# Decoder layer on one core: the output bias as a two-row matmul, and the mixing's first batch spread over the attention's last five steps

## The chip, the cores and the metric

The kernel runs on one core of a Trainium2 chip. The metric is the device time of one execution in microseconds (us); lower is better. Everything is float32; most large products are written as three single-pass matmuls on a high and a low part of each operand ("f32r" splits), so each product needs a "high" copy (ScalarE, ACT) and a "low" subtraction (VectorE, DVE, or GpSimd, POOL) of its operands.

## What is computed

A decoder layer on x (4 batches x 512 rows x 512):

```python
x = x + attn(layernorm(x))          # latent attention, 16 heads of 128, output bias W_O_b
x = x + mix(layernorm(x), ctx)      # below, "the mixing"
x = x + moe(layernorm(x))           # 8 experts, 2 of them per row, and a shared one

# the last lines of attn
attn = einsum('bhqk,bkhd->bqhd', softmax(scores), v).reshape(b, s, H * D)
output = attn @ W_O_w.T + W_O_b

# mix
query = ctx @ Wq.T + bq ; key = ctx @ Wk.T + bk
attention = softmax(einsum('bnd,bmd->bnm', query, key))
x_m = einsum('bln,bmn->blm', normed_x, attention)
```

## The kernel before

The program has four stages, one after the other: projections (to about 118 us), the attention (to about 875 us), the mixing (to about 1010 us) and the experts. All engines' queues are written out by hand; waits are semaphores with constants.

**The attention** has 64 units (`UNITS`), one for each of 16 heads and 4 batches, in software-pipelined steps u = -2 to 68 (`END`= 69). Step u runs, on each engine's queue, the quarters s = 0 to 3 of: the scores of unit u+1 and their softmax, the moves of unit u (`regroup<-probs`, 16 DMAs, four of them issued by POOL), the 32x32 transposes (`block_t<-regroup`, DVE) and the high and low parts (`pT`, ACT and POOL) of unit u-1, the product with the values (`bank<-pT,ckv`, PE) of unit u-2, and the scaling and split of the result (`mix_f` on DVE, `mixT` high on ACT, low on POOL) of unit u-3. `block_t` and `mix_f` are single buffers: the next transposes wait for `pt_low`, the next `mix_f` for `mixT_low`. Two units make a visit; each visit's output product (`bank<-n_sb,mixT`, six matmuls per tile of 128 rows) is added to `resid` by DVE (L1093), two tiles a step. The four visits of batches 0 to 3 in the last lap (steps 60 to 68) finish `resid`.

**The output bias** is a row that must be added to all 16 tiles of `resid`. In step 56 PE sums `ob_sum` over the partitions with a matrix of ones and DVE copies it to `ob_row` (128 equal rows). Behind each of the 16 last adds, POOL adds `ob_row` to the tile (L692). Only then may the mixing's statistics of the tile be taken (`obias_added`).

**The mixing** of a batch needs: its context split (`ctxT`), query and key (`project`, 12 matmuls, into `qk3`), scores and softmax (`score`, `invert`), the turned probabilities (`turn`, `pT3`), statistics of `resid` (`stats3`, `var3`, and `inverse_std` on POOL), centred rows (`center3`, `xn3`), turned rows (`rows3`, `xnT3`), then `mix` and `add`. `mixing()` writes one order for all engines; the work of batch b+1 is laid beside `mix` of batch b. Batch 0 has nothing to lie beside: before the loop it stands in `laps(..., {UNITS + 1: ..., UNITS + 2: ..., UNITS + 3: ...})`, which puts the weights' and context's split, `project(0)`, and the first scores with `stats3(0)` in front of steps 65, 66 and 67, and in the head of `mixing()`: `context(1)`, `center3(0, ...)`, `rows3(0, ...)`, the other scores, `invert`, `turn`, `stats3(1)`, `var3(1)`. `center3` (L989) is one `tensor_scalar` per tile. `split_bank` gives PE the two banks in which turned or projected data waits for ACT and DVE: 2 and 3. Bank 3 is also that of the value products of even units.

The tiles of the mixing lie over those of the attention (`late` over `latents` and `mid`), so what may start when also hangs on the homes.

## Time and profile before

| | us |
|---|---|
| median of 3 runs | 1506.69 (1505.41 to 1508.74) |
| the profiled execution | 1510.17 |
| its span | 1508.5 |

| stretch of the span, us | PE busy | POOL busy | DVE busy | PE's granted clock |
|---|---|---|---|---|
| 118 to 822, attention up to the last scores | 672.56 of 704 | 531.86 | 522.55 | 0.99 |
| 822 to 895, its end and the mixing's first batch | 47.49 of 73 | 45.73 | 43.90 | 0.83 |
| 895 to 1010, the mixing | 98.60 of 115 | 18.14 | 79.36 | 0.93 |
| 1010 to 1508, the experts | 472.72 of 498 | 154.39 | 200.52 | 0.98 |

Read it so: outside 822 to 895 the tensor engine is busy for over 85 of each 100 us; in those 73 us it stands for 25 us and has, while it works, less than the full clock.

### The profile page before, as it was taken

Reading aid. Unit: us, or ns where it says so; the run is one execution under the profiler, and the core shown is the slowest. Engines: PE = TensorE matmul, PEld = TensorE weight load, DVE = VectorE, ACT = ScalarE, POOL = GpSimd, SP = SyncE. Lnnn points to the kernel's source line nnn. Section 1 sums busy time; section 2 is a strip of 40 time slices with the busy share of each in tenths; the row PEclk is TensorE's granted clock in tenths of the full one; section 3 lists DMA queues with packets and bytes.
Section 4 is the critical chain, followed back from the end, with each engine's and each line's share of the span. In section 5 each row is a group of like instructions: output and inputs, shape, how many; then the busy total and the mean of one; then the engine's idle time right before and its main releaser. Section 6 shows DMA issues by size and latency. Waiting matters only on the chain.

```text
span 1508.5 us, 23970 instructions
## 1 busy us (share of the span) xinstructions
PE 1376.2 (91%) x6662; PEld 1139.3 (76%) x6663; DVE 904.7 (60%) x1631; ACT 667.2 (44%) x1426; POOL 765.1 (51%) x807
## 2 busy tenths in 40 slices
PE   4977989999999999999999667988999999999996
PEld 3755768777677776868777446777998888889995
DVE  5636767677777777777777577656433233232554
ACT  2335555465554655646555235423223445444221
POOL 1116768777786877868779731030732222421432
PEclk9999999999999999999999879989999999999999
DMA  4237867767777667777675200021633333352453
GB/s 171 100 126 223 236 192 227 230 201 225 217 211 231 207 204 236 213 221 213 201 205 146 51 14 1 1 88 70 239 119 121 133 134 134 133 182 79 152 160 111
DMA packets 120607, 239.76 MB, mean 159 GB/s; under 512 B 33041, under 2 KB 33041, under 8 KB 119154
## 3 DMA queue, kind: packets, MB, share of 16 engines
q1 hardware_dynamic: 72674, 105.34, 22.8%
q0 software_dynamic: 30272, 106.59, 22.7%
q10 hardware_dynamic: 17616, 27.28, 5.9%
q8 instruction: 22, 0.36, 0.1%
q14 instruction: 23, 0.19, 0.0%
HBM read 120.49 MB, written 43.12 MB: 108 GB/s over the span
## 4 chain that ended last, share of the span: by engine, by line
PE 24%; DMA 8%; DVE 6%; POOL 6%; ACT 5%; issue 4%; ACTq 1%; SPq 0%; DVEq 0%; POOLq 0%
PE bank L299 7%; PE bank L301 6%; PE bank L300 6%; DMA picked<-sorted_rows,choice_row 4%; DMA rows<-sorted_rows 3%; POOL pT L660 2%; PE bank L1546 1%; ACT ew L773 1%; DVE xn L989 1%; PE bank L1510 1%; PE bank L1563 1%; POOL resid L692 1%; POOL picked L763 1%; DVE xnT L1004 1%; DMA regroup<-probs 1%
## 5 line engine op out<-in xcount | busy, mean ns | idle before, releaser
L660 POOL TENSOR_TENSOR pT<-block_t,pT 128x512 fp32r<-128x512 f32 x256 | 328.0, 1291 | 116.3 <-ACT pT L773 115.6
L827 ACT ACTIVATE probs<-bank,negmax 128x512 f32<-128x512 f32 x256 | 175.8, 687 | 324.1 <-DVE negmax L1074 260.5
L1062 DVE STREAM_TRANSPOSE block_t<-regroup 128x512 f32<-128x512 f32 x256 | 178.9, 699 | 41.4 <-DMA regroup<-probs 38.4
L299 PE MATMUL bank<-ew,xT 128*128 128x352 f32 (+1 forms) x544 | 181.9, 334 | 1.8 <-DVE xT L1004 1.5
L1074 DVE TENSOR_REDUCE negmax<-bank 128x1 f32<-128x512 f32 x256 | 173.1, 676 | 7.8 <-PE bank L301 7.0
L301 PE MATMUL bank<-ew,xT 128*128 128x352 f32 (+1 forms) x544 | 176.0, 324 | 0.0
L300 PE MATMUL bank<-ew,xT 128*128 128x352 f32 (+1 forms) x544 | 175.8, 323 | 0.0
L722 POOL TENSOR_TENSOR ew<-ew_raw,ew 128x1408 f32 (+5 forms) x29 | 65.4, 2278 | 192.5 <-ACT ew L773 192.5
L773 ACT ACTIVATE pT<-block_t 128x512 fp32r<-128x512 f32 x256 | 158.7, 621 | 5.8 <-PE bank L301 3.1
L464 POOL DMA_DIRECT2D regroup<-probs x256 | 127.2, 503 | 29.9 <-ACT probs L827 25.4
L299 PE MATMUL bank<-ckvT,qT 128*128 128x512 f32 x256 | 107.6, 421 | 35.4 <-ACT probs L827 24.4
L299 PE MATMUL bank<-pT,ckv 128*128 128x512 f32 x256 | 110.1, 430 | 10.7 <-POOL pT L660 10.7
L1093 DVE TENSOR_TENSOR resid<-resid,bank 128x512 f32<-128x512 f32 x128 | 85.5, 668 | 52.7 <-PE bank L301 52.5
L1291 DVE TENSOR_TENSOR hid<-silu_g,bank 128x352 f32<-128x352 f32 x68 | 35.4, 520 | 133.3 <-ACT silu_g L923 133.3
L682 POOL TENSOR_TENSOR mixT<-mix_f,mixT 128x512 fp32r<-128x512 f32 x64 | 82.6, 1291 | 59.8 <-ACT mixT L773 59.6
L1007 DVE SCALAR_TENSOR_TENSOR qT<-bank,qb_now,qT 128x512 fp32r<-128x512 f32 x64 | 48.0, 751 | 105.5 <-ACT qT L845 105.5
L299 PE MATMUL bank<-n_sb,mixT 128*128 (+1 forms) x256 | 104.0, 406 | 7.4 <-POOL mixT L682 6.0
L299 PEld LDWEIGHTS bank<-ew,xT 128*128 128x128 f32 x544 | 102.8, 189 | 4.2 <-DVE xT L1004 2.3
L300 PEld LDWEIGHTS bank<-ew,xT 128*128 128x128 f32 x544 | 103.2, 190 | 0.0
L301 PEld LDWEIGHTS bank<-ew,xT 128*128 128x128 f32 x544 | 102.7, 189 | 0.0
L301 PE MATMUL bank<-n_sb,mixT 128*128 (+1 forms) x256 | 102.4, 400 | 0.0
L300 PE MATMUL bank<-n_sb,mixT 128*128 (+1 forms) x256 | 102.2, 399 | 0.0
(201 smaller groups left out, 3207.5 us busy)
## 6 DMA issues: line engine op xcount, KB each, us to landing
cqT<-cq_latents POOLq DMA_DIRECT2D x30, 1536.0 KB, 9.4
regroup<-probs SPq DMA_DIRECT2D x512, 64.0 KB, 3.1
regroup<-probs ACTq DMA_DIRECT2D x256, 64.0 KB, 3.1
regroup<-probs POOLq DMA_DIRECT2D x256, 64.0 KB, 2.7
inv_row<-inverse_sums SPq DMA_DIRECT2D x64, 256.0 KB, 3.8
sorted_rows<-zero_rows SPq DMA_DIRECT2D x56, 256.0 KB, 4.7
ew_raw<-gate_up_w POOLq DMA_DIRECT2D x10, 1408.0 KB, 6.1
rows<-sorted_rows SPq DMA_DIRECT2D x36, 256.0 KB, 2.6
```

The source lines that it names most:

```text
L299: pe.matmul(acc, lhs[1], rhs[0], start=first, stop=False)
L300: pe.matmul(acc, lhs[0], rhs[1], start=False, stop=False)
L301: return pe.matmul(acc, lhs[0], rhs[0], start=False, stop=final)
L464: eng.dma_start(regroup[32 * a:32 * a + 32, slot, g], probs[32 * g:32 * g + 32, slot, a]).then_inc(done[slot], 16)
L660: pool.tensor_tensor(pT[:, 1, j, :], block_t[:, j], f32(pT[:, 0, j, :]), ALU.subtract).then_inc(pt_low, 1)
L682: pool.tensor_tensor(mixT[:, x // 2 % 2, x % 2, 1, :], mix_f[:], f32(mixT[:, x // 2 % 2, x % 2, 0, :]), ALU.subtract).then_inc(mixT_low, 1)
L722: op = pool.tensor_tensor(ew[0:rws, pos % 2, 1, c0:c1], ew_raw[0:rws, c0:c1], f32(ew[0:rws, pos % 2, 0, c0:c1]), ALU.subtract)
L773: return act.activation(dst, src, ACT.Copy, scale=scale)
L827: act.activation(probs[:, (u + 1) % 2, :, s, :], bank[s % 2][:].rearrange("p (a k) -> p a k", a=G), ACT.Exp, bias=negmax[:, n % 8:n % 8 + ...
L1062: dve.transpose(block_t[:, j].rearrange("p (b r) -> p b r", r=32), regroup[:, w % 2].rearrange("p g t (j k) -> p (g t) j k", j=QT)[:, :, j ...
L1074: dve.tensor_reduce(negmax[:, n % 8:n % 8 + 1], bank[s % 2][:], AX.X, ALU.max, negate=True).then_inc(negmax_ready, 1)
L1093: dve.tensor_tensor(resid[:, t, :], resid[:, t, :], bank[6 + m % 2][:], ALU.add).then_inc(out_added, 1)
```

## The change

- The bias: `ob_row` and POOL's 16 adds go. DVE writes the summed bias as two rows, its high part and its remainder (`ob_pair`, in step 56); each of the 16 last output products starts with one more matmul of two rows (ones times `ob_pair`), so PE adds the bias. `stats3` waits for DVE's own add (`out_added`).
- The order: a function `opening(u, ...)` lays the first batch of the mixing (and `stats3(1)`, `var3(1)`, two `center3(1, ...)`) in front of the steps 64 to 68. The head of `mixing()` is gone.
- The split of `qkw` into its low part moves from DVE to POOL, in front of step 64, and `ctx_low(0)` from step 65 to 64.
- The split banks are 2 and 4, the turned rows for the router use bank 3; `xn3`, `xnT3` and `pT3` have other homes.

```diff
-        ob_ones = pack[:, 0:P]
-        ob_row = pack[:, P:P + D]
+        ob_ones = sb("ob_ones", [P, P], F32R, biases)
+        ob_high = sb("ob_high", [P, D], F32R, biases)[0:2, :]
+        ob_pair = sb("ob_pair", [P, D], F32R, biases)[0:2, :]
...
+        def opening(u, weights, context, project, score, invert, turn, stats3, var3, std3, center3, rows3):
+            if u == UNITS:
+                weights()
+                for s in range(QT):
+                    stats3(0, s)
+                var3(0)
+            if u == UNITS + 1:
+                std3(0)
+                project(0)
+                for s in range(QT):
+                    center3(0, s)
+            if u == UNITS + 2:
+                for s in range(2):
+                    score(0, s)
+                for s in range(2):
+                    rows3(0, s)
+                context(1)
+            if u == UNITS + 3:
+                for s in range(2):
+                    invert(0, s)
+                for s in range(2, QT):
+                    score(0, s)
+                for s in range(2, QT):
+                    rows3(0, s)
+                for s in range(QT):
+                    stats3(1, s)
+                var3(1)
+            if u == UNITS + 4:
+                std3(1)
+                for s in range(2, QT):
+                    invert(0, s)
+                for s in range(QT):
+                    turn(0, s)
+                for s in range(2):
+                    center3(1, s)
...
-            context(1)
-            for s in range(QT):
-                center3(0, s)
-            invert(0, 0)
-            invert(0, 1)
-            for s in range(QT):
-                rows3(0, s)
-                if s < 2:
-                    score(0, 2 + s)
-            for s in range(2, QT):
-                invert(0, s)
-            for s in range(QT):
-                turn(0, s)
-                stats3(1, s)
-            var3(1)
...
-                    for s in range(0 if b == 0 else 2, QT):
+                    for s in range(2, QT):
                         center3(b + 1, s)
...
-            return bank[2 + n % 2]
+            return bank[2 + 2 * (n % 2)]
...
-                    if outs_of(u, s) and outs_of(u, s)[0] >= (LAPS - 1) * B and u >= UNITS - LAP:
-                        bb, i = outs_of(u, s)
-                        t = QT * (bb % B) + i
-                        pool.wait_ge(ob_ready, 1)
-                        pool.wait_ge(out_added, QT * bb + i + 1)
-                        pool.tensor_tensor(resid[:, t, :], resid[:, t, :], ob_row, ALU.add).then_inc(obias_added, 1)
...
+            def mixing_weights():
+                pool.wait_ge(mixw_high, 1)
+                pool.tensor_tensor(qkw[:, 1], qkw_raw[:], f32(qkw[:, 0]), ALU.subtract).then_inc(mixw_high, 1)
+                ctx_low(0)
...
-                        dve.memset(ob_ones, 1.0).then_inc(ob_spread, 1)
+                        dve.wait_ge(vec_step, own(dve.memset(f32(ob_ones[:]), 1.0)))
+                        dve.tensor_copy(ob_ones[:], f32(ob_ones[:])).then_inc(ob_spread, 1)
...
-                        dve.tensor_copy(ob_row, bank[2][:]).then_inc(ob_ready, 1)
+                        dve.wait_ge(vec_step, own(dve.tensor_copy(ob_high, bank[2][0:2, :])))
+                        dve.wait_ge(vec_step, own(dve.tensor_tensor(ob_pair, bank[2][0:2, :], f32(ob_high), ALU.subtract)))
+                        dve.tensor_copy(ob_pair[0:1, :], f32(ob_high[0:1, :])).then_inc(ob_ready, 1)
...
-                dve.wait_ge(obias_added, QT * b + s + 1)
+                dve.wait_ge(out_added, QT * ((LAPS - 1) * B + b) + s + 1)
...
+                        if with_bias:
+                            pe.wait_ge(ob_ready, 1)
+                            pe.matmul(bank[6 + m % 2][:], ob_ones[0:2, :], ob_pair, start=True, stop=False)
...
-                    pe.wait_ge(mix_scaled, UNITS - 1)
+                    pe.wait_ge(q_low, UNITS)
```

POOL's queue, from its moves of unit 63 (step 63) to the last `mixT`. Before:

```order
L660 TENSOR_TENSOR pT<-block_t,pT 128x512 [waits pt_high] x2
L692 TENSOR_TENSOR resid<-resid,pack 128x512 [waits out_added,ob_ready]
L660 TENSOR_TENSOR pT<-block_t,pT 128x512 [waits pt_high]
L682 TENSOR_TENSOR mixT<-mix_f,mixT 128x512 [waits mixT_high]
L660 TENSOR_TENSOR pT<-block_t,pT 128x512 [waits pt_high]
L692 TENSOR_TENSOR resid<-resid,pack 128x512 [waits out_added,ob_ready]
L660 TENSOR_TENSOR pT<-block_t,pT 128x512 [waits pt_high] x2
L692 TENSOR_TENSOR resid<-resid,pack 128x512 [waits out_added,ob_ready]
L704 TENSOR_TENSOR ctxT<-ctx_raw,ctxT 128x1024 [waits ctx_high]
L660 TENSOR_TENSOR pT<-block_t,pT 128x512 [waits pt_high]
L682 TENSOR_TENSOR mixT<-mix_f,mixT 128x512 [waits mixT_high]
```

and now:

```order
L689 TENSOR_TENSOR pT<-block_t,pT 128x512 [waits pt_high] x3
L737 TENSOR_TENSOR qkw<-qkw_raw,qkw 128x512 [waits mixw_high]
L726 TENSOR_TENSOR ctxT<-ctx_raw,ctxT 128x1024 [waits ctx_high]
L689 TENSOR_TENSOR pT<-block_t,pT 128x512 [waits pt_high]
L711 TENSOR_TENSOR mixT<-mix_f,mixT 128x512 [waits mixT_high]
L689 TENSOR_TENSOR pT<-block_t,pT 128x512 [waits pt_high] x3
L665 TENSOR_TENSOR rstd<-vareps,neg_half 128x4 [waits var_ready]
L689 TENSOR_TENSOR pT<-block_t,pT 128x512 [waits pt_high]
L711 TENSOR_TENSOR mixT<-mix_f,mixT 128x512 [waits mixT_high]
L726 TENSOR_TENSOR ctxT<-ctx_raw,ctxT 128x1024 [waits ctx_high]
L711 TENSOR_TENSOR mixT<-mix_f,mixT 128x512 [waits mixT_high]
```

The bias adds are out of the queue; the splits of `qkw` and `ctxT`, the first inverse deviation and the second context stand between the attention's own instructions.

DVE's queue around its last two `mix_f` (units 62 and 63, steps 65 and 66). Before:

```order
L1004 SCALAR_TENSOR_TENSOR qkw<-qkw_raw,qkw 128x512 [waits mixw_high]
L1082 TENSOR_TENSOR mix_f<-bank,inv_row 128x4x4x32 [waits mixT_low,inv_loaded0,pv_product]
L1093 TENSOR_TENSOR resid<-resid,bank 128x512 [waits out_ready] x2
L1007 SCALAR_TENSOR_TENSOR qk<-bank,qkb,qk 128x512 [waits mix_high] x2
L1082 TENSOR_TENSOR mix_f<-bank,inv_row 128x4x4x32 [waits mixT_low,inv_loaded1,pv_product]
L1093 TENSOR_TENSOR resid<-resid,bank 128x512 [waits out_ready] x2
L1127 TENSOR_REDUCE negmax<-bank 128x1 [waits scores3_ready] x2
L976 BN_STATS stats<-resid 128x6 [waits obias_added] x4
```

and now:

```order
L1032 SCALAR_TENSOR_TENSOR qk<-bank,qkb,qk 128x512 [waits mix_high] x2
L1014 TENSOR_SCALAR xn<-resid,moments,rstd 128x512 [waits rstd_ready] x4
L1107 TENSOR_TENSOR mix_f<-bank,inv_row 128x4x4x32 [waits mixT_low,inv_loaded0,pv_product]
L1118 TENSOR_TENSOR resid<-resid,bank 128x512 [waits out_ready] x2
L1152 TENSOR_REDUCE negmax<-bank 128x1 [waits scores3_ready] x2
L1029 SCALAR_TENSOR_TENSOR xnT<-bank,xnT 128x4x128 [waits mix_high] x2
L1107 TENSOR_TENSOR mix_f<-bank,inv_row 128x4x4x32 [waits mixT_low,inv_loaded1,pv_product]
L1118 TENSOR_TENSOR resid<-resid,bank 128x512 [waits out_ready] x2
```

Both `mix_f` now stand behind steps of the mixing: that of unit 62 behind `project` and four `center3`, that of unit 63 behind two score maxima and two `rows3`. The statistics `stats3(0)` have moved ahead of all these rows, to step 64.

## Rows read from the trace of the kernel before

**Rows 1.** Busy time by stretch: length, each engine's busy us, clock, DMA share.
```profile
811.00:822.00 11.00, 10.48 (x44) 7.81 (x43) 9.37 (x16) 7.29 (x18) 10.98 (x12) 1.00 0.50 135
822.00:833.00 11.00, 6.40 (x24) 4.27 (x24) 5.19 (x10) 4.71 (x11) 10.98 (x13) 0.98 0.95 231
...
876.00:895.00 19.00, 8.97 (x38) 6.18 (x38) 12.59 (x20) 7.73 (x15) 4.68 (x3) 0.70 0.08 28
```

**Rows 2.** The chain that ended last, between 820 and 900: start, length, what.
```profile
849.14 2.31 POOL ctxT L704
...
876.25 5.17 DVE xn L989 x4
```

**Rows 3.** POOL in order of time: start, length, instruction, idle time before it.
```profile
822.25 1.30 POOL L682 TENSOR_TENSOR mixT<-mix_f,mixT 128x512 fp32r<-128x512 f32 x1
...
824.74 1.28 POOL L692 TENSOR_TENSOR resid<-resid,pack 128x512 f32<-128x512 f32 x1
...
829.70 1.97 POOL L464 DMA_DIRECT2D regroup<-probs  x4
...
851.42 1.25 POOL L660 TENSOR_TENSOR pT<-block_t,pT 128x512 fp32r<-128x512 f32 x1
...
854.95 1.28 POOL L682 TENSOR_TENSOR mixT<-mix_f,mixT 128x512 fp32r<-128x512 f32 x1 [2.27 <-ACT mixT L773]
...
862.62 1.26 POOL L682 TENSOR_TENSOR mixT<-mix_f,mixT 128x512 fp32r<-128x512 f32 x1 [3.81 <-ACT mixT L773]
...
873.23 1.04 POOL L636 TENSOR_TENSOR rstd<-vareps,neg_half 128x4 f32<-128x4 f32 x1 [4.21 <-DVE vareps L983]
```

**Rows 4.** PE in order of time, the same columns; L299 to L301 are the three single-pass matmuls.
```profile
814.31 0.39 PE L300 MATMUL bank<-n_sb,mixT 128*128 128x512 f32 x1
814.54 0.40 PE L301 MATMUL bank<-n_sb,mixT 128*128 128x512 f32 x1
...
820.52 0.50 PE L299 MATMUL bank<-ckvT,qT 128*128 128x512 f32 x1
...
852.73 0.62 PE L299 MATMUL bank<-pT,ckv 128*128 128x512 f32 x1 [2.97 <-POOL pT L660]
...
863.94 0.79 PE L299 MATMUL bank<-n_sb,mixT 128*128 128x512 f32 x1 [3.13 <-POOL mixT L682]
...
869.23 0.63 PE L299 MATMUL bank<-n_sb,mixT 128*128 128x512 f32 x1
...
895.28 0.76 PE L299 MATMUL bank<-ctxT,qkw 128*128 128x512 f32 x1 [0.31 <-DVE pT L1004]
```

**Rows 5.** DVE in order of time, the same columns.
```profile
845.28 7.95 DVE L1004 SCALAR_TENSOR_TENSOR qkw<-qkw_raw,qkw 128x512 fp32r<-128x512 f32 x1
...
860.84 1.04 DVE L1082 TENSOR_TENSOR mix_f<-bank,inv_row 128x512 f32<-128x512 f32 x1
...
870.07 2.46 DVE L976 BATCH_NORM_STATS2 stats<-resid 128x6 f32<-128x512 f32 x4
...
876.17 5.26 DVE L989 TENSOR_SCALAR xn<-resid,moments,rstd 128x512 f32<-128x512 f32 x4
...
889.82 0.21 DVE L1133 RECIPROCAL rowinv<-rowsum 128x1 f32<-128x1 f32 x2
...
900.65 3.98 DVE L989 TENSOR_SCALAR xn<-resid,moments,rstd 128x512 f32<-128x512 f32 x4
```

**Rows 6.** ACT in order of time, the same columns.
```profile
820.37 0.62 ACT L773 ACTIVATE mixT<-mix_f 128x512 fp32r<-128x512 f32 x1
...
884.70 0.69 ACT L884 ACTIVATE probs<-bank,negmax 128x512 f32<-128x512 f32 x1 [1.35 <-DVE negmax L1127]
...
885.37 0.59 ACT L773 ACTIVATE xnT<-bank 128x512 fp32r<-128x512 f32 x1
```

**Rows 7.** All of a line's instructions: count, shortest/median/longest ns, first and last start.
```profile
L989 DVE TENSOR_SCALAR xn<-resid,moments,rstd x48: 528/541/2612, 13.7 to 1006.9; 128x512 f32<-128x512 f32 x48
```

**Rows 8.** Groups by line and shape: count, busy us, mean ns, idle before.
```profile
L299 PE MATMUL bank<-ew,hidT 96*128 96x512 f32 x37 | 14.7, 398 | 0.0
```

More of the change, by code:

```diff
@@ L355, in decoder_kernel, with openings @@
                     lambda b, m: proj_no.update({("latent", b, m): len(proj_no) + 1}), lambda b: None, lambda j: None)
[L361 to L378 removed]
+        def opening(u, weights, context, project, score, invert, turn, stats3, var3, std3, center3, rows3):
[33 more added lines that the diff above has]
+                    center3(1, s)
+        def openings(*parts):
+            return {u: lambda u=u: opening(u, *parts) for u in range(UNITS, END)}
+        def mixing(context, project, score, invert, turn, stats3, var3, center3, rows3, mix, add, var4, center4, rows4):
             for b in range(B):
@@ L435, in decoder_kernel @@
         count_projects = lambda b: [count_mix("project")(b, i) for i in range(2)]
-        count_projects(0)
+        for u in range(UNITS, END):
+            opening(u, none, none, count_projects, none, none, count_mix("turn"), none, none, none, none, count_mix("rows3"))
         mixing(none, count_projects, none, none, count_mix("turn"), none, none,
@@ L711, in var4_pool @@
                     load_expert(0)
+            def mixing_weights():
+                pool.wait_ge(mixw_high, 1)
+                pool.tensor_tensor(qkw[:, 1], qkw_raw[:], f32(qkw[:, 0]), ALU.subtract).then_inc(mixw_high, 1)
+                ctx_low(0)
             for b in range(2):
                 pool.wait_ge(cq_spilled[b], 16 * B // 2)
-            laps(pool, iteration, {UNITS + 1: lambda: ctx_low(0), UNITS + 3: lambda: inverse_std(0)})
+            laps(pool, iteration, openings(mixing_weights, ctx_low, none, none, none, none, none, none, lambda b: inverse_std(0),
+                                           none, none))
             def expert_low(pos):
@@ L1170, in center4 @@
                 center(xn4[:, QT * b + s, :], b, s, norm_of["4", b], 1).then_inc(norm4_ready, 1)
-            def first_scores():
-                score_max(0, 0)
-                score_max(0, 1)
-                for s in range(QT):
-                    stats3(0, s)
-                var3(0)
-            laps(dve, iteration, {UNITS + 1: mixing_weights, UNITS + 2: lambda: project_low(0), UNITS + 3: first_scores})
+            laps(dve, iteration, openings(none, none, project_low, score_max, invert3, turn_low, stats3, var3, none, center3,
+                                          rows3_low))
             mixing(none, project_low, score_max, invert3, turn_low, stats3, var3, center3, rows3_low, none, add, var4,
@@ L1434, in iteration @@
                         pe.wait_ge(ob_spread, 1)
-                        pe.matmul(bank[2][:], ob_ones, ob_sum[:], start=True, stop=True).then_inc(ob_product, 1)
+                        pe.matmul(bank[2][:], f32(ob_ones[:]), ob_sum[:], start=True, stop=True).then_inc(ob_product, 1)
                     if has(v):
@@ L1447, in iteration @@
                         slot = (bb // B + lap) % 2
+                        with_bias = u >= UNITS - LAP and bb >= (LAPS - 1) * B
+                        if with_bias:
+                            pe.wait_ge(ob_ready, 1)
+                            pe.matmul(bank[6 + m % 2][:], ob_ones[0:2, :], ob_pair, start=True, stop=False)
                         for j in range(2):
                             op = mm3(pe, bank[6 + m % 2][:], both(mixT[:, bb % 2, j], slice(i * P, (i + 1) * P)),
-                                     (n_sb[:, slot, 0, j, :], n_sb[:, slot, 1, j, :]), j == 0, j == 1)
+                                     (n_sb[:, slot, 0, j, :], n_sb[:, slot, 1, j, :]), j == 0 and not with_bias, j == 1)
                         op.then_inc(out_ready, 1)
@@ L1529, in rows4 @@
                     logits((t - 1) // QT, (t - 1) % QT)
-            def first_scores():
-                scores3(0, 0)
-                scores3(0, 1)
-            laps(pe, iteration, {UNITS + 2: lambda: project3(0), UNITS + 3: first_scores})
+            laps(pe, iteration, openings(none, none, project3, scores3, none, turn3, none, none, none, none, rows3))
             pe.wait_ge(rout_loaded, 16)
```

19 lines of the change are left out of this document (8 added, 11 removed).

## The prediction, made before the run

> **What bounds the kernel now.** I read the busy time by stretch first [rows 1]. Before 822 us the tensor engine is full (10.48 of 11 us). In 822 to 833 it works 6.40 of 11 us while POOL works 10.98 of 11; in 876 to 895 it works 8.97 of 19 at a granted clock of 0.70, and POOL too has little left (4.68). So there are two different stretches to win from. The chain that ended last [rows 2] says the same: up to 853 us it runs over POOL's instructions, ctx_low among them, and after 876 over `center3` on DVE. The queues in order of time then show the hand-overs. POOL has its last part of `pT` at 851.42, then waits for `mixT` at 854.95 and 862.62 [rows 3]. PE starts the output product that needs the last `mixT` at 863.94, and `project(1)`, the first work that belongs to the mixing's loop, only at 895.28 [rows 4]. DVE explains both waits for `mixT`: the low part of `qkw` lasts 7.95 us, and the last `mix_f` starts at 860.84, behind `project(0)` [rows 5].
>
> I follow two milestones: the end of the last `mixT` (862.62 + 1.26 = 863.9) and the start of `project(1)` (895.28). Everything after `project(1)` is a chain of waits between engines with POOL and the DMAs far from full, so what is gained there should arrive at the end.
>
> **First part: POOL's run, steps 62 to 65.** The starting point hardly moves. The first `mixT` of the run waits for ACT's copy, which ends at 820.37 + 0.62 = 821.0 [rows 6]; before, POOL came to it at 822.25 [rows 3]. From there POOL has, before: 3 `mixT` and 12 `pT` at 1.25 us from start to start (18.75), the moves (1.97), six bias adds (7.5), and `ctx_low(0)` (2.3, [rows 2]): 822.25 + 30.5 = 852.8, and the trace has 851.42 + 1.25 = 852.7, so this list is the bound. Now: the same 18.75 + 1.97, `ctx_low(0)` 2.3, the low part of `qkw` 1.25 (same shape as a `pT` part) and one inverse deviation 1.04 [rows 3]: 25.3, so 846.3. The six adds save 7.5, the two new rows give back 2.3, the earlier start 1.2.
>
> The bias goes to PE: 16 matmuls of two rows. Full matmuls follow each other at 0.23 us (814.31, 814.54 [rows 4]). The trace has no matmul of two rows; the nearest has 96 rows and a mean of 398 ns, as the full ones have 390 to 400 [rows 4, 8], so I take 0.23 us each. Below nothing is excluded, since it is an instruction more; the other end is open, and is a rival below. Up to 822 us four of them lie on PE's full queue, 0.9 us, but they delay only the last scores (820.52 [rows 4]), whose moves POOL reaches at 826 in either case. They are in the counts below. In a sentence of its own: the Trainium skill, page "TensorE: Matmul & The Clock Gate", section "Why this matters for your kernels", says that a single matmul over few rows takes the time of a full one, which would leave the sum as it is; no row here shows two rows. DVE's extra instructions in step 56 (one copy, one subtraction, a short copy) are at most some 1.5 us where DVE idles 1.6 of 11 us [rows 1]; I cost them at nothing, and at 1.5 without that cover.
>
> **Second part: steps 64 to 66, the new neighbours.** The attention's own chain now has the mixing in front of it. `stats3(0)` (2.46 [rows 5], 3.0 with its variance) stands ahead of unit 63's transposes; POOL does not need those before 840, so it is hidden. POOL ends `mixT` of unit 61 at 821.0 + 12 x 1.25 + 1.97 + 2.3 = 840.3. Then PE: output product with bias, 7 matmuls. After idle times of 3 us PE ran at half clock (852.73; from 863.94 to 869.23 twelve matmuls took 5.3 us, 0.44 each [rows 4]), so 3.1: 843.4; `project(0)`, 12 x 0.23: 846.2. ACT's copies (0.7 and 0.6 [rows 6]) give the last `pT` its high part at 847.5, since `project` stands ahead of it there, and POOL its low part at 848.7: this new wait costs 2.4 of what POOL had won. DVE: `project` low 847.6, then four `center3`. They cost 2.1 alone (4 x 0.53, [rows 7]) and 5.26 beside POOL [rows 5]; here POOL has one instruction (1.25) and then waits for DVE itself, so I take 3.2: 850.8. `mix_f` of unit 62: 851.8; ACT and POOL: 853.7 (before 854.95 + 1.28 = 856.2 [rows 3]).
>
> A rule of the skill speaks against this place. The row shows that an instruction of DVE on two SBUF operands took 7.95 us while POOL ran without a gap, and that `center3` has a median of 541 ns and a longest of 2612 ns [rows 5, 7]. The Trainium skill, page "SBUF — State Buffer", section "Who interferes with whom", says that such a DVE instruction, and a two-port copy or `tensor_scalar`, shares a port pair with GpSimd as an exclusive lock, and whoever comes second is blocked for the whole instruction. The trace agrees, and more: the 7.95 us span several instructions of POOL. By the rule with one block per `center3` the four would take 4 x (0.53 + 1.25) = 7.1 us, by my count 3.2; the sum would be 3.9 us worse.
>
> Last `mixT`: PE after 846.2 has 26 matmuls (four value products, two output products), 852.2, two scores 853.6; maximum 0.7, exponential with its sum 0.9 [rows 6], two `rows3` copies 1.2, low part 0.7: 857.1. Only then DVE's `mix_f` (1.04): 858.1. ACT is ready at 858.7, but POOL has `ctx_low(1)` first (from 857.4, 2.3) and ends the last `mixT` at 861.0. Before: 863.9. **Gain so far 2.9.**
>
> **Third part: from the last `mixT` to `project(1)`.** Before: 895.3 - 863.9 = 31.4. Now the first scores, the statistics, `center3(0)` (5.26), half of `rows3` and two exponentials are behind us. What is left: 7 + 6 matmuls at 0.44, since PE has again waited 5 us: 866.7; maximum, exponential, two copies, low part, 3.5: 870.2; `stats3(1)` and variance 3.0 and two adds 1.2 on DVE ahead of the reciprocals, 0.2: 874.6. From the reciprocals at 889.82 to `project(1)` at 895.28 the turning took 5.5 [rows 4, 5]: 880.1. One output product, now behind the turning: 1.6 at full clock: 881.7. **Gain so far 13.6.** After `project(1)` only two of four `center3(1)` stand ahead of `rows3(1)`: they took 3.98 for four [rows 5], of which two unhindered ones are 1.0. **Sum 14.6.**
>
> The span would be 1508.5 - 14.6 = 1493.9, the profiled execution 1510.2 - 14.6 = 1495.6. That execution is 3.5 us above the median of 1506.7, to which the difference applies: **1492**.
>
> **The rivals.** (a) Convoy: the new neighbours eat more. `center3` takes 5.3 or 7.1 in step 65, `mixT` of unit 63 is no earlier than before (863.9), and the low clock holds to the turning (2 us more). Then `project(1)` is at about 887 and the gain 9: 1498. For it speaks that DVE, ACT and PE each have several mixing steps ahead of an attention step, and that POOL's idle times (3.81 us [rows 3]) show the chain, not the engine, to be the limit; against, that `stats3` and `center3` leave the worst place, after 870. (b) More: PE stays at full clock after 840, since its idle times shrink (the half clock cost 0.2 on some 20 matmuls, 4.2 us), and `center3` takes 2.1: 5.3 more, 1487. The clock of 0.70 in 876 to 895 [rows 1] shows what there is to recover. (c) Slower: a matmul of two rows between full ones costs PE a drain. All 16 lie on the path or just off it; from 0.23 + 14.6 / 16 = 1.14 us each the gain is gone, and at 1.5 us it would be 16 x 1.27 = 20 us worse than my sum, 1512. Only the 96-row row speaks, against it. (d) The time is given back: the change doesn't bring its gain to the end, because PE falls to half clock in the mixing's loop for some 60 of its matmuls more (60 x 0.21 = 12.6 us), now that a different step meets the idle time: 1505.
>
> **How the numbers follow.** Forecast 0.57, (a) 0.20, (b) 0.13, (c) 0.04, (d) 0.06. A measurement of this kernel can tell about 0.2%, 3 us, from no change; (d) is counted as the same, (c) as slower, the others as faster: 0.90, 0.06, 0.04. The range takes in (a) and (b) with 1.5 us for the spread of the runs: 1485 to 1500, and leaves out (c) and (d).
>
> **What would show it.** Right: no POOL instruction on `resid`; the last part of `pT` on POOL near 847 and not before 845; the last `mixT` ends near 861; `project(1)` near 882; the low part of `qkw` on POOL at 1.25 us; two-row matmuls 0.23 us after their predecessor at full clock. From `project(1)` on, the same rows as before at the same distances. Wrong: `center3` in step 65 over 5 us and a `mixT` at 864 or later (a); a granted clock above 0.9 between 842 and 880 (b); a gap behind each `ob_pair` matmul (c); from `project(1)` to the end of the span more than the 613.2 us of before (1508.5 - 895.3), less 1 (d).

## The result, and the profile after

| | before | after |
|---|---|---|
| median, us | 1506.88 (4 runs, 1505.41 to 1508.74) | 1495.94 (4 runs, 1494.97 to 1499.45) |
| ratio, 95% interval | 1 | 0.9925 (0.9909 to 0.9942) |
| profiled execution, its span | 1510.17, 1508.5 | 1499.45, 1497.8 |

The change made the kernel 10.9 us faster, where 14.6 was forecast. The profiled spans differ by 10.7. A second set of seven executions of the same code (c1_after, below) has a median 7.0 us below the kernel before as run beside it, so the size of the gain is known to a few us only.

First the busy time by stretch, in the stretches of [rows 1]. The columns are the length, then PE, PE's weight loads, DVE, ACT and POOL with their counts, the granted clock, the DMA share and GB/s.

```profile
811.00:822.00 11.00, 11.00 (x45) 7.67 (x43) 9.18 (x15) 6.91 (x16) 8.01 (x9) 1.00 0.42 110
822.00:833.00 11.00, 10.58 (x40) 6.87 (x39) 6.96 (x13) 5.79 (x11) 10.98 (x12) 1.00 0.99 247
876.00:895.00 19.00, 15.35 (x60) 11.91 (x61) 10.95 (x17) 7.00 (x11) 3.23 (x2) 0.82 0.00 1
```

The tensor engine, which worked 6.40 of the 11 us after 822 before, now works 10.58. POOL is still full there, but has less left to do after it. POOL in order of time shows that (L689 is the low part of `pT`, L711 that of `mixT`); these lines answer to [rows 3]:

```profile
819.79 1.29 POOL L711 TENSOR_TENSOR mixT<-mix_f,mixT 128x512 fp32r<-128x512 f32 x1 [0.59 <-ACT mixT L801]
...
833.02 1.28 POOL L737 TENSOR_TENSOR qkw<-qkw_raw,qkw 128x512 fp32r<-128x512 f32 x1
834.27 2.36 POOL L726 TENSOR_TENSOR ctxT<-ctx_raw,ctxT 128x1024 fp32r<-128x1024 f32 x1
...
838.96 1.27 POOL L711 TENSOR_TENSOR mixT<-mix_f,mixT 128x512 fp32r<-128x512 f32 x1 [1.10 <-ACT mixT L801]
840.18 3.73 POOL L689 TENSOR_TENSOR pT<-block_t,pT 128x512 fp32r<-128x512 f32 x3
843.88 1.04 POOL L665 TENSOR_TENSOR rstd<-vareps,neg_half 128x4 f32<-128x4 f32 x1
849.01 1.28 POOL L689 TENSOR_TENSOR pT<-block_t,pT 128x512 fp32r<-128x512 f32 x1 [4.09 <-ACT pT L801]
853.67 1.29 POOL L711 TENSOR_TENSOR mixT<-mix_f,mixT 128x512 fp32r<-128x512 f32 x1 [3.38 <-ACT mixT L801]
859.48 2.36 POOL L726 TENSOR_TENSOR ctxT<-ctx_raw,ctxT 128x1024 fp32r<-128x1024 f32 x1 [4.53 <-ACT ctxT L801]
861.80 1.26 POOL L711 TENSOR_TENSOR mixT<-mix_f,mixT 128x512 fp32r<-128x512 f32 x1
```

No instruction on `resid` is left, `qkw` takes 1.28 us here instead of 7.95 on DVE, and POOL is done with its run at 844.9, not 852.7. Then it waits: 4.09 us for ACT's last `pT`, 3.38 for `mixT`, 4.53 for the context. The last `mixT` ends at 863.06, hardly before the 863.88 of [rows 3].

PE in order of time, answering to [rows 4]. L302 to L304 are the three single-pass matmuls, L1470 the new matmul of two rows.

```profile
816.41 0.40 PE L304 MATMUL bank<-pT,ckv 128*128 128x512 f32 x1
816.74 0.49 PE L1470 MATMUL bank<-ob_pair,ob_ones 2*128 2x512 f32 x1
817.16 0.50 PE L302 MATMUL bank<-n_sb,mixT 128*128 128x512 f32 x1
817.50 0.39 PE L303 MATMUL bank<-n_sb,mixT 128*128 128x512 f32 x1
...
820.05 0.40 PE L302 MATMUL bank<-ckvT,qT 128*128 128x512 f32 x1
...
837.91 0.50 PE L302 MATMUL bank<-pT,ckv 128*128 128x512 f32 x1 [2.37 <-POOL pT L689]
...
840.28 0.79 PE L1470 MATMUL bank<-ob_pair,ob_ones 2*128 2x512 f32 x1 [1.40 <-POOL mixT L711]
...
843.73 0.63 PE L302 MATMUL bank<-ctxT,qkw 128*128 128x512 f32 x1
...
847.53 0.40 PE L302 MATMUL bank<-pT,ckv 128*128 128x512 f32 x1
...
863.12 0.79 PE L1470 MATMUL bank<-ob_pair,ob_ones 2*128 2x512 f32 x1 [4.29 <-POOL mixT L711]
...
879.65 1.69 PE L1514 MATMUL bank<-ident,probs 128*128 128x128 f32 x8 [4.21 <-DVE pT L1029]
881.26 0.79 PE L1470 MATMUL bank<-ob_pair,ob_ones 2*128 2x512 f32 x1
...
884.71 0.63 PE L302 MATMUL bank<-ctxT,qkw 128*128 128x512 f32 x1
```

`project(1)` starts at 884.71 (before 895.28): 10.6 us of the 10.7 are won by then, 0.5 of them ahead of the attention's last scores (820.05, before 820.52). Two things cost more than forecast. The two-row matmul starts 0.33 us after its predecessor, the next starts 0.42 after it and the one behind that 0.34, where full matmuls follow each other at 0.23: 1.09 for three gaps. Without it there would be two gaps, 0.46, so it costs 0.63, not 0.23. And PE is at half clock in three pieces; the granted clock is the last column but two of these windows:

```profile
840.28:846.16 5.88, 5.88 (x14) 4.34 (x14) 1.02 (x2) 0.41 (x1) 4.64 (x4) 0.51 0.31 106
846.16:863.12 16.96, 12.67 (x55) 8.95 (x53) 10.74 (x15) 6.54 (x12) 6.15 (x4) 1.00 0.00 0
863.12:870.47 7.35, 7.35 (x22) 5.48 (x22) 2.21 (x5) 2.39 (x5) 0.00 (x0) 0.54 0.19 71
881.26:887.10 5.84, 5.84 (x14) 4.33 (x14) 2.67 (x5) 0.60 (x1) 0.00 (x0) 0.51 0.00 0
```

0.51 is the level of 1.2 GHz, 1.00 that of 2.4. Each half-clock piece follows idle time of PE: 1.40 and 4.29 us just before it, and 4.21 ahead of the turning at 879.65, in which the clock fell (mean 0.65 over 879.65 to 881.26).

DVE in order of time, answering to [rows 5]:

```profile
831.76 2.46 DVE L1001 BATCH_NORM_STATS2 stats<-resid 128x6 f32<-128x512 f32 x4
...
834.67 1.99 DVE L1008 TENSOR_SCALAR vareps<-moments 128x4 f32<-128x4 f32 x1
...
849.12 2.83 DVE L1014 TENSOR_SCALAR xn<-resid,moments,rstd 128x512 f32<-128x512 f32 x4
851.87 1.05 DVE L1107 TENSOR_TENSOR mix_f<-bank,inv_row 128x512 f32<-128x512 f32 x1
...
872.59 2.46 DVE L1001 BATCH_NORM_STATS2 stats<-resid 128x6 f32<-128x512 f32 x4
...
875.50 0.17 DVE L1008 TENSOR_SCALAR vareps<-moments 128x4 f32<-128x4 f32 x1
...
876.77 0.21 DVE L1158 RECIPROCAL rowinv<-rowsum 128x1 f32<-128x1 f32 x2
...
890.12 3.08 DVE L1014 TENSOR_SCALAR xn<-resid,moments,rstd 128x512 f32<-128x512 f32 x2
```

The four `center3` take 2.83 us in their new place. The second set of statistics (872.59) stands ahead of the reciprocals (876.77) on which the turning waits. The first set (831.76) and its variance now stand ahead of `mix_f` of unit 61. The chain that ended last, as in [rows 2], runs over them:

```profile
831.84 2.40 DVE stats L1001 x4
834.87 1.71 issue
836.57 0.70 DVE block_t L1087
837.27 0.95 DVE mix_f L1107
838.25 0.64 ACT mixT L801
838.96 1.28 POOL mixT L711
```

POOL waits 1.10 us for this `mixT` (838.96, above).

### The profile page after: what moved, and what is told of

It reads as the page before. It is cut to its first block, busy times and chain, and to the rows that moved or that the text cites. A ratio compares the mean times of both kernels' runs of the same rounds, so it can differ in the third digit from the quotient of the medians.

```text
span 1497.8 us, 23973 instructions
## 1 busy us (share of the span) xinstructions
PE 1383.3 (92%) x6678; PEld 1143.0 (76%) x6679; DVE 898.0 (60%) x1633; ACT 667.9 (45%) x1426; POOL 746.8 (50%) x792
## 4 chain that ended last, share of the span: by engine, by line
PE 33%; DVE 5%; ACT 5%; DMA 4%; issue 3%; POOL 2%; ACTq 1%; DVEq 0%; POOLq 0%; SPq 0%
PE bank L302 10%; PE bank L304 9%; PE bank L303 9%; DMA rows<-sorted_rows 3%; PE bank L1565 2%; ACT ew L801 1%; PE bank L1582 1%; PE bank L1533 1%; DMA picked<-sorted_rows,choice_row 1%; POOL pT L689 1%; ACT probs L912 1%; DVE stats L1001 1%; DVE xn L1014 1%; PE bank L1549 1%; ACT pT L801 1%
## 5 line engine op out<-in xcount | busy, mean ns | idle before, releaser
L689 POOL TENSOR_TENSOR pT<-block_t,pT 128x512 fp32r<-128x512 f32 x256 | 328.2, 1293 | 120.9 <-ACT pT L801 120.2
L302 PE MATMUL bank<-ew,xT 128*128 128x352 f32 (+1 forms) x544 | 182.2, 335 | 1.8 <-DVE xT L1029 1.5
L304 PE MATMUL bank<-ew,xT 128*128 128x352 f32 (+1 forms) x544 | 176.5, 324 | 0.0
L303 PE MATMUL bank<-ew,xT 128*128 128x352 f32 (+1 forms) x544 | 176.1, 324 | 0.0
L302 PE MATMUL bank<-ckvT,qT 128*128 128x512 f32 x256 | 107.7, 421 | 33.4 <-ACT probs L855 22.0
L302 PE MATMUL bank<-pT,ckv 128*128 128x512 f32 x256 | 109.4, 427 | 3.0 <-POOL pT L689 2.9
L711 POOL TENSOR_TENSOR mixT<-mix_f,mixT 128x512 fp32r<-128x512 f32 x64 | 82.7, 1291 | 58.5 <-ACT mixT L801 58.4
L302 PE MATMUL bank<-n_sb,mixT 128*128 (+1 forms) x256 | 105.4, 412 | 2.3 <-POOL mixT L711 2.3
L302 PEld LDWEIGHTS bank<-ew,xT 128*128 128x128 f32 x544 | 103.2, 190 | 4.2 <-DVE xT L1029 2.3
L303 PEld LDWEIGHTS bank<-ew,xT 128*128 128x128 f32 x544 | 103.5, 190 | 0.0
L304 PEld LDWEIGHTS bank<-ew,xT 128*128 128x128 f32 x544 | 103.0, 189 | 0.0
L304 PE MATMUL bank<-n_sb,mixT 128*128 (+1 forms) x256 | 102.8, 402 | 0.0
L303 PE MATMUL bank<-n_sb,mixT 128*128 (+1 forms) x256 | 102.2, 399 | 0.0
```

Of the source, the lines that this page charges most:

```text
L302: pe.matmul(acc, lhs[1], rhs[0], start=first, stop=False)
L303: pe.matmul(acc, lhs[0], rhs[1], start=False, stop=False)
L304: return pe.matmul(acc, lhs[0], rhs[0], start=False, stop=final)
L689: pool.tensor_tensor(pT[:, 1, j, :], block_t[:, j], f32(pT[:, 0, j, :]), ALU.subtract).then_inc(pt_low, 1)
L711: pool.tensor_tensor(mixT[:, x // 2 % 2, x % 2, 1, :], mix_f[:], f32(mixT[:, x // 2 % 2, x % 2, 0, :]), ALU.subtract).then_inc(mixT_low, 1)
```

## The experiments

**The measure.** The execution time of one kernel scatters by 8 to 13 us (c1_after 1493.5 to 1502.1, e1_bias_only 1494.0 to 1506.5), so beside the ratio I read the **stretch** from the first matmul of the attention's last scores (820.52 in [rows 4], 820.05 above) to `project(1)`. In two profiles of the changed kernel it is 64.7 and 64.6; every other kernel has one profile, so that its stretch would repeat as well is assumed. It is split at the end of the last `mixT`; "tail" is from `project(1)` to the end of the span. The four columns in the middle are of one profiled execution of each kernel, which need not be a typical one (1506.3 us for e1_bias_only, 1499.9 for e4_quarter2). Much of the scatter lies ahead of the stretch: the last scores start between 815.4 us (e6) and 825.5 (e4). Each ratio is to the kernel before as run beside that kernel, with medians from 1506.6 to 1507.7.

| kernel | to the last `mixT` | from there | stretch | tail | median (runs) | ratio to before |
|---|---|---|---|---|---|---|
| before | 43.4 | 31.4 | 74.8 | 613.2 | 1506.9 (4) | |
| after | 43.0 | 21.7 | 64.7 | 613.1 | 1495.9 (4) | 0.9925 (0.9909 to 0.9942) |
| c1_after, the same code | 42.7 | 21.9 | 64.6 | 609.7 | 1499.6 (7) | 0.9949 (0.9931 to 0.9968) |
| e1_bias_only | 37.9 | 28.0 | 65.9 | 614.8 | 1500.1 (12) | 0.9958 (0.9938 to 0.9977) |
| e2_order_only | 47.6 | 19.6 | 67.3 | 609.6 | 1495.9 (7) | 0.9933 (0.9910 to 0.9956) |
| e3_bias_rows128 | 41.9 | 20.2 | 62.1 | 608.6 | 1496.0 (6) | 0.9929 (0.9906 to 0.9953) |
| e7_no_bias | 42.4 | 19.6 | 62.0 | 613.9 | 1490.2 (4) | 0.9881 (0.9862 to 0.9899) |
| e4_quarter2 | 39.2 | 19.4 | 58.7 | 614.1 | 1495.6 (6) | 0.9926 (0.9902 to 0.9950) |
| e5_quarter2_rows128 | 38.9 | 18.5 | 57.3 | 616.7 | 1494.7 (6) | 0.9924 (0.9906 to 0.9941) |
| e9_stats_behind_turn | 43.3 | 19.1 | 62.4 | 612.6 | 1498.6 (5) | 0.9941 (0.9925 to 0.9957) |
| e8_turn_first | 38.5 | 15.3 | 53.7 | 610.5 | 1488.8 (6) | 0.9888 (0.9871 to 0.9905) |
| e11_quarter1 | 41.0 | 17.4 | 58.4 | 614.0 | 1493.6 (4) | 0.9908 (0.9892 to 0.9924) |
| e10_quarter3 | 36.3 | 15.5 | 51.7 | 611.5 | 1488.1 (4) | 0.9879 (0.9862 to 0.9897) |
| e6_qkw_on_pool | 44.6 | 31.4 | 76.0 | 615.9 | 1509.8 (12) | 1.0016 (1.0002 to 1.0031) |

### The two parts of the change, alone

`e2_order_only` is the kernel after with POOL's 16 adds put back and the two-row matmuls out (below), so it also has the new banks and homes and the low part of `qkw` on POOL, which no run takes apart from the new order; `e1_bias_only` is the kernel before with the reverse edit.

```diff
-                            pe.matmul(bank[6 + m % 2][:], ob_ones[0:2, :], ob_pair, start=True, stop=False)
...
+                        pool.tensor_tensor(resid[:, t, :], resid[:, t, :], ob_row, ALU.add).then_inc(obias_added, 1)
```

> The kernel before with the bias part alone: the two-row matmul in place of POOL's 16 adds, the mixing's order as before. Theory A (both parts win, each by taking POOL and the hand-overs off the chain): POOL's run from 822 to 853 us loses six adds of 1.25 us, 7.5, and its start 1.2, but the last mixT is then held by DVE's low part of qkw and by project(0); PE pays some 0.6 us for each two-row matmul, as the changed kernel's trace shows (0.42 to the next matmul and 0.34 after that, in place of 0.23), on perhaps eight of them. Time 1500 to 1502 against 1506.9. Rival B (the order alone makes the gain; POOL was idle behind and only late by its adds): 1505 or more. Rival C (the bias makes it all): 1497 or less.

> The changed kernel with the bias part undone: POOL adds the bias row to the 16 tiles as before, the mixing's first batch is spread over the last five steps. Theory A: POOL's run to the last part of pT gets its six adds back (7.5 us), but PE gets the two-row matmuls off (some 4 us on the path), so 1498 to 1501. Rival B (the order makes the gain): 1496 or less. Rival C (the bias makes it all): 1505 or more.

Measured: the bias alone shortens the stretch by 8.9 us, the order alone by 7.5, both by 10.1. **They overlap by 6.3.** Ahead of the last `mixT` the bias wins 5.5 us (43.4 to 37.9), since POOL's adds stood there, and the order costs 4.2 (43.4 to 47.6), where DVE, ACT and PE now have mixing work in front of the attention's (the experiments with quarters, below, test that reading). Together they almost cancel (43.0), and that is why this milestone hardly moved. Most of the overlap lies behind it: alone the bias wins 3.4 us there (31.4 to 28.0) and the order 11.8 (31.4 to 19.6), together only 9.7. In the new order the bias part wins nothing there: without any bias matmul this piece is 19.6 (e7, below), the same as with POOL's adds, and the two-row matmuls add 2.1 to it.

In the medians e1 came as expected (1500.1). e2 did not: 1498 to 1501 was expected, and its 1495.9 is that of both parts together (ratios 0.9933 and 0.9925, each inside the other's interval). Beside the new order the totals do not show what the bias part is worth; the stretch, one profile each, says 2.6 us (67.3 to 64.7).

### The two-row matmul

`e3_bias_rows128` gives the same 16 matmuls 128 rows, 126 of them zero. `e7_no_bias` leaves them out and so leaves out the output bias.

```diff
-                            pe.matmul(bank[6 + m % 2][:], ob_ones[0:2, :], ob_pair, start=True, stop=False)
+                            pe.matmul(bank[6 + m % 2][:], ob_ones[:], ob_wide[:], start=True, stop=False)
```

> The changed kernel, with the bias matmul over all 128 rows (ones times a tile that holds the two rows and 126 rows of zeros), not over two. Theory A (a matmul over another number of rows breaks the overlap of weights and matmuls around it, 0.32 + 0.42 + 0.34 us in place of 0.23 + 0.23): the matmul then follows at 0.23 us and each of the 16 costs 0.38 us less, some eight to twelve of them on the path: 3 to 5 us faster than the changed kernel, 1491 to 1493. Rival B (the gap comes from another operand pair or from the first of a group, not from the rows): the same gaps and 1496.

> The changed kernel with the 16 bias matmuls left out (the output bias is then missing; nothing else differs), to measure their whole price by itself. From the profile of the changed kernel one two-row matmul costs PE 0.32 + 0.42 + 0.34 - 2 x 0.23 = 0.61 us at full clock. Theory A: the twelve behind the last scores are nearly all on the path: the stretch from the last score to project(1), 64.7 us, shrinks by 4 to 6, that is by 0.23 to 0.4 us a matmul more than the 128-row form gave (62.1). Rival B (only those next to a hand-over count): 62 us, no better than the 128-row form.

PE in order of time in e3_bias_rows128 (L303 to L305 are there the three single-pass matmuls):

```profile
811.77 0.39 PE L305 MATMUL bank<-pT,ckv 128*128 128x512 f32 x1
812.00 0.40 PE L1473 MATMUL bank<-ob_pair,ob_ones 128*128 128x512 f32 x1
812.24 0.39 PE L303 MATMUL bank<-n_sb,mixT 128*128 128x512 f32 x1
812.47 0.39 PE L304 MATMUL bank<-n_sb,mixT 128*128 128x512 f32 x1
```

The gaps are 0.23, 0.24 and 0.23. The number of rows alone made the difference for PE: the matmuls are as many, as wide and in the same places (DVE clears the wide tile once, in step 56). The stretch is 62.1 with full rows, 62.0 without any bias matmul, 64.7 with two rows. So the cadence is settled, and the two-row form cost 2.6 us of stretch (1.4 where the same edit was made on top of e4, 58.7 to 57.3). Padded to 128 rows the bias matmuls cost nothing more that the stretch shows, which is rival B of e7; theory A had asked 4 to 6 us. In time e3 was expected at 1491 to 1493 and came at 1496.0, as the changed kernel did: the medians do not resolve the 2.6 us. That e7 is 6 us lower in median than e3 at an equal stretch has no explanation in the rows.

### Where the mixing's steps stand among the attention's

`e4_quarter2` moves the openings on PE, ACT, DVE and POOL from the start of their step behind its first two quarters, so that `mix_f`, `mixT` and the value products of those quarters go first. e5 is that with full rows in the bias matmul.

```diff
-                before.get(u, none)()
-                iteration(u, 0)
+                iteration(u, 0, before.get(u, none))
...
+                    if s == 2:
+                        mid()
```

> The changed kernel, with each opening laid in front of the third quarter of its step, on all engines, not in front of the step: the attention's value product, mix_f, mixT and the last part of pT come before the mixing's work. Theory A (what my sum missed is the convoy: the last mixT ended at 863.1 and not at 861.0, since mix_f of units 62 and 63 stand behind center3, score maxima and rows3): the last mixT ends at 856 to 858, PE keeps its clock there, and the time is 1490 to 1492. Rival B (what is won ahead of the last mixT is lost behind it, as the mixing's steps come later in turn): 1495 to 1497. Rival C (mixing steps pushed behind the attention's cost more than they free): 1498 or more.

> The changed kernel with both edits tried alone before: each opening in front of its step's third quarter (alone: stretch 58.7 us), and the bias matmul over 128 rows (alone: stretch 62.1). Theory A (the two losses are independent: the convoy ahead of the last mixT, and PE's broken overlap at each two-row matmul): the stretch is 56 to 57 us and the time 6 to 8 us under the changed kernel's in this call. Rival B (what the stretch wins is given back behind project(1) by the granted clock, whose low phases fall elsewhere): the stretch is as short, the time within 3 us of the changed kernel's. Rival C (the losses overlap): stretch 58 or more.

> The changed kernel once more, unchanged, so that the others of this call stand beside it on the same chip. Executions of one kernel differ by some 5 us here, mostly in the attention ahead of the change (the last scores stand at 818 to 825 us in the six profiles so far), so each run is also read by the stretch from the attention's last score to project(1), which the order alone sets: 74.7 us in the kernel before, 64.7 in the changed one. Expected: 64 to 65.5 us in the stretch, 1495 to 1497 in all.

Measured: the last `mixT` comes 3.8 us earlier against its score, the stretch is 6.0 shorter (e4) and 7.4 (e5). So mixing work queued ahead of attention work did delay it, by about the 4.2 us that the parts showed. The median of e4, 1495.6, shows none of it, where 1490 to 1492 had been expected. Its profiled execution doesn't say where it went: the last scores started 5.4 us later than in after (825.49 against 820.05), ahead of the edit's effect, and the tail is 1.0 longer. The control c1_after, the same code as after, has a stretch of 64.6 and a median of 1499.6 (1495 to 1497 had been expected), with runs from 1493.5 to 1502.1 in two groups (1493.5 to 1494.9, 1499.6 to 1502.1). Beside it e5, with 1494.7, is 4.9 us faster, where theory A had 6 to 8. The profile of e5 gives 7.0 us back in the tail against that of c1 (616.7, 609.7): 2.7 before the router's last matmuls, 2.9 in them and 1.4 behind. Why, beyond what follows on these matmuls, is not known.

One place in which the tails differ can be seen: the router's matmuls at the end of the mixing (L1533 in both), in after and then in c1_after, PE in order of time.

```profile
998.50 6.83 PE L1533 MATMUL bank<-routw,xT 128*128 128x8 f32 x32
```

```profile
996.04 3.95 PE L1533 MATMUL bank<-routw,xT 128*128 128x8 f32 x32
```

The same code runs its last 32 router matmuls in 3.95 us, at a granted clock of 0.92, or in 6.83, at 0.50. All profiles with 3.8 to 4.1 us there (c1, e2, e3, e8, e10) have tails of 608.6 to 611.5; all with 6.83 (before, after, e1, e4, e5, e6, e7, e9, e11) 612.6 to 616.7. It explains 2.9 us of such a difference. What decides it was not tried.

### The turning ahead of the second statistics

In the changed order, step 67 has `stats3(1)` and `var3(1)` before the reciprocals of step 68. `e9_stats_behind_turn` lays them between the turned blocks again and puts the two `center3(1)` back behind `project(1)`; `e8_turn_first` has that, the openings at quarter 2 and full rows.

```diff
-                for s in range(QT):
-                    stats3(1, s)
-                var3(1)
...
                 for s in range(QT):
                     turn(0, s)
+                    stats3(1, s)
+                var3(1)
+                std3(1)
```

> The changed kernel with one edit: stats3(1) and var3(1) between the turnings, not ahead of the last reciprocals, and all center3(1) behind project(1). Alone on top of the two other edits the stretch went from 57.3 to 53.7 us. Theory A: the same 3 to 3.6 us here (64.7 to about 61.5), 0.9 of it given back at project(2), and 1493 to 1496 in all. Rival B (here PE's late turning hides it): less than 1.5 us.

> As the kernel with both edits, and stats3(1), var3(1) moved from ahead of the last reciprocals to between the turnings, as the kernel before had them, with all four center3(1) behind project(1). In the changed kernel DVE takes the statistics (2.46 and 0.5 us) ahead of the reciprocals for which ACT, PE and project(1) wait. Theory A: the stretch shrinks by another 3 us (53 to 54), and 0.9 us of that is given back at project(2), by the two center3(1) that go back behind project(1): 2 us better than the kernel with both edits. Rival B (the turning is bound by the scores and their exponentials, not by the statistics): the stretch is as before and the time 1 us worse.

Measured: e9 alone shortens the stretch by 2.3 us against after, less than the 3 to 3.6 expected, and its median, 1498.6, lies above the 1493 to 1496 expected: the time of e9 shows no gain. e8 shortens the stretch by 3.6 against e5, as expected, and is the first kernel with all its work whose ratio is apart from the changed kernel's (0.9888). DVE in order of time in e8 shows the new order, the statistics in the gaps of the turning:

```profile
872.41 0.21 DVE L1164 RECIPROCAL rowinv<-rowsum 128x1 f32<-128x1 f32 x2
874.45 0.69 DVE L1031 SCALAR_TENSOR_TENSOR pT<-bank,pT 128x512 fp32r<-128x512 f32 x1 [1.82 <-ACT pT L801]
875.05 0.69 DVE L1003 BATCH_NORM_STATS2 stats<-resid 128x6 f32<-128x512 f32 x1
875.65 0.68 DVE L1031 SCALAR_TENSOR_TENSOR pT<-bank,pT 128x512 fp32r<-128x512 f32 x1
```

### The best place

`e10_quarter3` and `e11_quarter1` are e8 with the openings in front of the fourth and the second quarter (`if s == 3`, `if s == 1`).

> The kernel with all three edits (opening in front of the third quarter, 128-row bias matmul, statistics behind the turning; 1488.8 us, stretch 53.7), with the openings in front of the fourth quarter. Theory A (what still holds the last mixT is POOL's weight splits, 3.65 us, ahead of unit 63's low parts in step 64): two of these low parts then come first, and the last mixT is 2 us earlier, but project(0) and the first scores come one output product later (1.6 us): stretch 52 to 54. Rival B (the third quarter is the best place, each later one delays the mixing's chain by what it frees): 55 or more.

> As before, with all three edits, with the openings in front of the second quarter: behind the attention's mix_f on DVE and the last low part of pT on POOL, but ahead of mixT's halves on ACT and POOL. Theory A (it is mix_f behind center3 and rows3 that cost; the second quarter frees it already): stretch 53 to 56. Rival B (mixT's halves behind the exponentials and ctx_low(1) count as much): 57 or more.

The stretch falls with each quarter that the openings go back: 58.4 at 1, 53.7 at 2, 51.7 at 3. That e11 is at 58.4, and not at 53 to 56, fits its rival B: freeing `mix_f` is not enough, the halves of `mixT` behind the mixing's steps count too. e10 has the lowest time of all that compute everything, though e8's 1488.8 can't be told from it: **1488.1 us, ratio 0.9879 (0.9862 to 0.9897)**, 18.7 us below before and apart from both measurements of the changed kernel. Its stretch as one window, and that of before and of after, in three views (columns as in [rows 1]):

```profile
821.53:873.27 51.74, 43.10 (x183) 32.59 (x182) 34.56 (x62) 23.50 (x45) 30.21 (x25) 0.94 0.31 87
```

```profile
820.52:895.28 74.76, 48.46 (x171) 34.24 (x171) 45.36 (x63) 24.26 (x46) 47.19 (x39) 0.83 0.23 62
```

```profile
820.05:884.71 64.66, 51.97 (x184) 35.87 (x183) 39.13 (x70) 23.69 (x45) 30.92 (x26) 0.86 0.24 67
```

The change took 16.3 us of POOL's work out of the stretch (47.19 to 30.92) and left PE without work for 12.7 us of it (before 26.3). e10 leaves 8.6, and PE is busy for 43.1 us where it was for 52.0. Of these 8.9 us, 5.1 come with the full rows in the bias matmul (e3 has 46.85 us of PE work in its stretch, at a clock of 0.87); the other 3.8 come with e10's order, which has a granted clock of 0.94.

### Was the long `qkw` a cost?

The 7.95 us of [rows 5] were the longest instruction of the stretch. `e6_qkw_on_pool` is the kernel before with that one instruction moved to POOL:

```diff
+            def mixing_weights():
+                pool.wait_ge(mixw_high, 1)
+                pool.tensor_tensor(qkw[:, 1], qkw_raw[:], f32(qkw[:, 0]), ALU.subtract).then_inc(mixw_high, 1)
+                ctx_low(0)
```

> The kernel before with one part of the change alone: the low part of qkw on POOL instead of DVE (in front of step 65). On DVE it took 7.95 us beside POOL's unbroken run and held mix_f of unit 62 to 853.2. Theory A (it is off the path that counts: POOL is the bound until 853 and gets 1.25 us more, and mixT of unit 62 is not what the next product waits for): the last mixT moves by less than 1.5 us, the time is within 2 us of the kernel before. Rival B (the 7.95 us were on the path): the stretch is 3 us or more shorter than 74.7 and so is the time.

Measured: 1.0016 (1.0002 to 1.0031), no gain. DVE in order of time in e6:

```profile
844.13 0.69 DVE L1098 TENSOR_TENSOR resid<-resid,bank 128x512 f32<-128x512 f32 x1 [2.77 <-PE bank L301]
852.77 0.69 DVE L1098 TENSOR_TENSOR resid<-resid,bank 128x512 f32<-128x512 f32 x1 [7.95 <-PE bank L301]
```

In that place DVE now has no work for 7.95 us (that it is the same number is chance), until PE's next product, which waits for POOL, and POOL got one instruction of 1.26 us more. `mixT` of unit 62 on POOL does come sooner, 33.5 us after the last scores and not 34.4, but the last `mixT` comes 1.2 later, and the stretch is 1.2 us longer: in the old order the long `qkw` delayed nothing that counts. In the new order it was not tried on DVE.

## Why the prediction was right in direction and too high in size

The range of 1485 to 1500 held the time, and that of the second set (1499.6) just so; the forecast of 1492 was 3.9 us low. By its own steps, in after's profile:

| step | forecast | measured | late by |
|---|---|---|---|
| `mixT` of unit 61 ends | 840.3 | 840.2 | -0.1 |
| `project(0)` ends | 846.2 | 847.5 | 1.3 |
| output products end, the first scores begin | 852.2 | 854.4 | 2.2 |
| last `mixT` ends | 861.0 | 863.1 | 2.1 |
| reciprocals | 874.6 | 876.8 | 2.2 |
| last output product begins | 880.1 | 881.3 | 1.2 |
| `project(1)` | 881.7 | 884.7 | 3.0 |
| from `project(1)` to the end | 612.2 | 613.1 | 0.9 |

- **POOL's run** was right as the bound: six adds off, two rows on, which e1 bears out (5.5 us won ahead of the last `mixT`). That unit 61 came within 0.1 us is luck, two errors of one size. The run started at 819.79 and not at 821.0, 1.2 us early. And **`stats3(0)` ahead of unit 63's transposes**, put at nothing as hidden, was not: statistics and variance took 4.9 us (831.76 to 836.66) where 3.0 was taken, `mix_f` of unit 61 stood behind them, and POOL waited 1.10 us for it, in c1_after 1.09. The chain that ended last runs over these statistics, as shown above. No run tried them in another place in step 64 alone.
- **The new wait** of the last `pT` on POOL was right in kind: it starts at 849.01, behind `project(0)` and ACT's copies. The forecast had 847.5. PE did not feel it: it works without idle time from 840.28 to 858.8.
- **Mis-sized term 1, the clock: 2.4 us.** The prediction put seven matmuls at half clock at 840 and `project(0)` behind them at 0.23 each. The half clock held to 846.16, and `project(0)` took 3.8 us (843.73 to 847.53) instead of 2.8. It put the last output product at full clock, 1.6 us; it ran at half clock, 3.45 (881.26 to 884.71), of which the clock is 7 x 0.20 = 1.4.
- **Mis-sized term 2, the two-row matmul: 2.0 us.** 0.23 us was taken, by the nearest row, of 96 rows; it is 0.63. On the path are the one at 840.28 (the product took 3.45, forecast 3.1), two between 847.5 and 854.4 (26 matmuls in 6.9, forecast 6.0), one at 863.12 (6.0, forecast 5.7) and the rest of the last product (0.45). e3 shows by the row count alone that this was worth 2.6 us of stretch.
- **Smaller terms, -1.4 us.** The turning took 4.5 us from the reciprocals to the last product (876.77 to 881.26), forecast 5.5; second statistics and adds 4.2, forecast 4.4; the rest 0.2. 2.4 + 2.0 - 1.4 = 3.0, the lateness of `project(1)`.
- **`center3` in step 65** was right to 0.4 us: 3.2 forecast, 2.83 measured, beside one instruction of POOL (849.01). The 7.1 us of one block for each of the four did not come.
- **`center3(1)` after `project(1)`.** The two that remain took 3.08 us (890.12) against 3.98 for four, so 0.9 instead of 1.0. The end of the span has almost none of it: 613.1 against 613.2 of before. In this profile the loop after `project(1)` gave it back; where was not traced. Since the same code has 609.7 in c1_after, one profile can't show a term of this size.

3.0 and 0.9 are the 3.9 us by which the forecast of the span (1493.9, measured 1497.8) was too low, and so the forecast of the gain too high. So the mechanism held and two sizes were off. How near the total came is partly chance: of the span's gain 0.5 us lie ahead of the last scores, which start anywhere from 815.4 to 825.5 us in these profiles.

**The rivals.** (a), the convoy at 1498, is 2 us from the result on the other side, and half of it was there: the half clock did reach the turning, and the last `mixT`, for which I forecast a gain of 2.9 us, gained 0.8 (863.06 against 863.88). That the openings stand in its way is shown by e4, where it comes 3.8 us earlier against the last scores and the stretch is 6.0 shorter. Its price for `center3` was wrong. (b) fell: the granted clock between 842 and 880 is 0.86, as that of the stretch; only the later orders come above 0.9 in the stretch (e4 0.91, e8 0.93, e10 0.94). (c) was right that two rows break PE's cadence, at 0.40 us above my price and not 1.27. (d) did not come: the tail, 613.1, is past the 612.2 that was named as its sign, but by 0.9 us and not by the 12.6 of (d), and in c1_after it is 609.7.

What I did not forecast is how much an order of the same steps matters. The changed kernel still had 13 of the 23 us by which e10 shortened the stretch (74.8 to 51.7); e10 took them with the same steps in other places and full rows in the bias matmul.

## What to carry to other kernels

When work of the next stage is threaded into the end of a pipeline, lay it behind the last instructions that the pipeline still needs in that step and not at the step's start: here the same steps two quarters later shortened the stretch by 6.0 us. The gains of two edits in one stretch need not add, here 8.9 and 7.5 gave 10.1; test each alone. Where identical code scatters by 8 us or more, compare a stretch between two fixed instructions as well as the total, and believe a gain in the total only when both say so.
